# Moving the last norm's variance and one unscaling from VectorE to GpSimd in a small vision transformer

**Profile.** One profiled execution on the slowest core, in us unless ns is written; L12 is line 12 of the kernel. 1 busy time (PEld: TensorE's weight loads), 2 busy tenths in 40 slices (PEclk: granted clock), 3 DMA queues, 4 the chain that ended last, 5 costly groups with the idle time before them and its releaser, 6 DMA issues.

```text
span 117.9 us, 4347 instructions
## 1 busy us (share of the span) xinstructions
PE 101.1 (86%) x1650; PEld 73.4 (62%) x1655; DVE 90.5 (77%) x307; ACT 86.1 (73%) x221; POOL 76.8 (65%) x110
## 2 busy tenths in 40 slices
PE   5999999999999999999999998896989974683420
PEld 2359985987986789876688675774863522321210
DVE  5229798657569676596996897999989899997661
ACT  0408135599977896979868899897989988959540
POOL 6830019256257549767868926999999997957421
PEclk9999999999999999999999999999999999859555
DMA  3999999960000000000000000000000001111112
GB/s 137 250 273 267 236 286 233 333 162 3 0 6 0 0 0 3 6 0 6 0 6 6 8 6 0 6 6 8 0 6 0 3 0 39 33 33 33 33 33 67
DMA packets 5385, 7.44 MB, mean 63 GB/s; under 512 B 819, under 2 KB 3893, under 8 KB 5366
## 3 DMA queue, kind: packets, MB, share of 16 engines
q1 hardware_dynamic: 5106, 6.59, 21.3%
q10 hardware_dynamic: 260, 0.59, 1.7%
HBM read 6.39 MB, written 0.79 MB: 61 GB/s over the span
## 4 chain that ended last, share of the span: by engine, by line
PE 45%; POOL 27%; issue 12%; DVE 9%; ACT 4%; POOLq 1%; another core or an unknown queue 0%; DVEq 0%
PE ps L1386 14%; POOL RO L322 12%; PE ps L1341 6%; POOL st L327 5%; PE ps L1354 5%; POOL x_in L335 4%; PE ps L1443 3%; PE ps L1444 3%; POOL st L339 2%; DVE y L1114 2%; DVE st L1079 2%; PE ps L1453 1%; DVE yf L1074 1%; POOL st L343 1%; PE ps L1454 1%
## 5 line engine op out<-in xcount | busy, mean ns | idle before, releaser
L322 POOL TENSOR_TENSOR RO<-VO,neg_half 128x12 f32<-128x12 f32 x8 | 18.5, 2316 | 3.1 <-DVE VO L1042 3.1
L1386 PE MATMUL ps<-tokwT,xT 128*128 128x192 f32 x96 | 17.4, 329 | 0.0
L1386 PEld LDWEIGHTS ps<-tokwT,xT 128*128 128x128 f32 x96 | 15.5, 190 | 0.8 <-issue 0.3
L304 POOL TENSOR_TENSOR st<-st,neg_half 128x1 f32<-128x1 f32 x8 | 5.3, 664 | 12.7 <-ACT junk L462 12.7
L309 POOL TENSOR_TENSOR h<-st,half_pow 128x2 f32<-128x2 f32 x8 | 6.5, 816 | 10.6 <-DVE st L902 10.6
L1341 PE MATMUL ps<-fill 128*128 128x512 bf16 x29 | 10.4, 506 | 1.4 <-DVE fill L802 1.2
L335 POOL TENSOR_TENSOR x_in<-yf,gout_bc 128x512 f32<-128x512 f32 x8 | 10.4, 1299 | 0.7 <-DVE yf L1074 0.5
L327 POOL TENSOR_TENSOR st<-st,root_pow 128x3 f32<-128x3 f32 x8 | 7.2, 895 | 3.2 <-DVE st L1026 3.0
L1543 PEld LDWEIGHTS ps<-vaug,pT 32*32 32x32 f32 x768 | 7.4, 104 | 2.5 <-issue 1.9
L1543 PE MATMUL ps<-vaug,pT 32*32 32x17 f32 x768 | 8.2, 181 | 0.9 <-DVE vaug L1002 0.4
L628 ACT ACTIVATE x_in<-x_in,cst,st 128x512 f32<-128x512 f32 x8 | 6.5, 813 | 2.6 <-DVE st L1088 2.4
(11 more groups left out here) (249 smaller groups left out, 329.0 us busy)
## 6 DMA issues: line engine op xcount, KB each, us to landing
x_in<-in_x_dram SPq DMA_DIRECT2D x6, 512.0 KB, 9.6
win_s<-in_L_ffn_w_in_dram SPq DMA_DIRECT2D x1, 768.0 KB, 11.7
out_dram<-y SPq DMA_DIRECT2D x8, 96.0 KB, 1.6
tokw_a<-in_L_tok_W_dram ACTq DMA_DIRECT2D x1, 384.0 KB, 2.9
wr_a<-in_L_attn_Wqkv_dram SPq DMA_DIRECT2D x1, 288.0 KB
wout_a<-in_L_ffn_w_out_dram SPq DMA_DIRECT2D x1, 256.0 KB, 11.7
gout_bc<-in_L_ffn_g_out_dram SPq DMA_DIRECT2D x1, 256.0 KB, 5.7
tokw_b<-in_L_tok_W_dram ACTq DMA_DIRECT2D x1, 192.0 KB, 6.5
```

The costliest lines, as they stand in the source:

```text
L322: g.tensor_tensor(RO[:, t % 2, :], VO[:, t % 2, :], neg_half[:], ALU.pow).then_inc(s["ro"], 1)
L1386: ins = m.matmul(ps[:, 2 + t % 2, 0:D], xT[:, g, k, o:o + P], tokwT[:, k, :], start=(k == 0), stop=(k == KC - 1))
```

**Timings so far.**

- time, median of 3 runs: 119.48 us (119.47 to 119.58)
- profiled execution: 119.62 us, of which its span 117.9 us
- TensorE matmul busy: 101.1 us (86%)
- VectorE busy: 90.5 us (77%)
- ScalarE busy: 86.1 us (73%)
- GpSimd busy: 76.8 us (65%)

**Computes.**

```python
h = _layernorm_affine(patches @ W.T + b)                 # token norm
h = _layernorm(h + attention(h))                         # 12 heads, each with a norm of its own
def bitlinear(x, w, g):
    x_norm = x * rsqrt(mean(x * x) + 1e-6) * g
    x_q = activation_quant(x_norm)                       # scale 127 / max|x_norm| of the token
    return x_q @ weight_quant(w).T
up, gate = split(bitlinear(h, w_in, g_in))               # 512 each
f = bitlinear(silu(gate) * up, w_out, g_out)
h = _layernorm(h + f)                                    # the last norm
```

**Modification.** The variance of the last norm leaves VectorE's list for all eight tiles. GpSimd computes it with a tensor_scalar ahead of the power, waits for its own result, and then raises it. For tile 2 alone, the unscaling factor is computed on GpSimd too, between the roots of block 5 and the gain of tile 3; VectorE's `scale_mid(2)` signals a semaphore of its own for it. In VectorE's list one `undo_mid` and eight `last_var` go.

```diff
--- before.py
+++ after.py
@@ -162,7 +162,7 @@
             dq4 wti_mm wto_mm wia_ev wib_ev wo_ev temp
             s_mm p_done pv_mm sq_done vo ro an_done anT_mm anT_ev pr_mm z_done ss3
             ve3 s3 qs4 xr_done xqT_mm xqT_ev fg_mm fu_mm silu_f yf_done ms5 r5 yg_done qs5 yr_done
-            zT_mm zT_ev f2_mm z2_done nm_done ss6 ve6 r6 res_done""".split()
+            zT_mm zT_ev f2_mm z2_done nm_done ss6 mm5_2 dq5_2 r6 res_done""".split()
         s = {n: sem("s_" + n) for n in names}
 
         def low(buf, t):
@@ -338,8 +338,16 @@
                 pool.wait_ge(s["ms5"], t + 1)
                 g.tensor_tensor(c(t, A5, 2), c(t, MS5).to_broadcast([P, 2]), half_pow[:], ALU.pow).then_inc(s["r5"], 1)
 
+            def undo_mid(t):
+                pool.wait_ge(s["mm5_2"], 1)
+                pool.wait_ge(s["r5"], t + 1)
+                pool.wait_ge(s["s3"], t + 1)
+                g.tensor_scalar(c(t, DQ5), c(t, MM5), c(t, R5), c(t, S3), ALU.mult, ALU.mult).then_inc(s["dq5_2"], 1)
+
             def last_rstd(t):
-                pool.wait_ge(s["ve6"], t + 1)
+                pool.wait_ge(s["ss6"], t + 1)
+                pool.wait_ge(s["s3"], t + 1)
+                link(g.tensor_scalar(c(t, VE6), c(t, SS6), 1.0 / D, c(t, EV3), ALU.mult, ALU.add))
                 g.tensor_tensor(c(t, R6), c(t, VE6), neg_half[:, 0:1], ALU.pow).then_inc(s["r6"], 1)
 
             token_rstd(0)
@@ -397,6 +405,7 @@
             mid_roots(2)
             head_rstd(7)
             block_roots(5)
+            undo_mid(2)
             gain_mid(3)
             block_roots(6)
             mid_roots(3)
@@ -1081,11 +1090,24 @@
             def scale_mid(t):
                 dve.wait_ge(s["r5"], t + 1)
                 need("mx5", t)
-                tick(v.tensor_scalar(c(t, MM5), c(t, MX5), 1.0 / 127.0, c(t, A5), ALU.mult, ALU.max), "mm5", t)
+                ins = v.tensor_scalar(c(t, MM5), c(t, MX5), 1.0 / 127.0, c(t, A5), ALU.mult, ALU.max)
+                if t == 2:
+                    ins.then_inc(s["mm5_2"], 1)
+                else:
+                    tick(ins, "mm5", t)
 
             def inverse_mid(t):
-                need("mm5", t)
+                if t == 2:
+                    dve.wait_ge(s["mm5_2"], 1)
+                else:
+                    need("mm5", t)
                 v.reciprocal(c(t, QS5), c(t, MM5)).then_inc(s["qs5"], 1)
+
+            def need_dq5(t):
+                if t == 2:
+                    dve.wait_ge(s["dq5_2"], 1)
+                else:
+                    need("dq5", t)
 
             def undo_mid(t):
                 need("mm5", t)
@@ -1095,19 +1117,15 @@
                 dve.wait_ge(s["f2_mm"], t + 1)
                 if t >= 2:
                     dve.wait_ge(s["res_done"], t - 1)
-                need("dq5", t)
+                need_dq5(t)
                 v.scalar_tensor_tensor(out=z2[:, t % 2, :], in0=ps[:, 5, 0:D], scalar=c(t, DQ5),
                                        in1=y[:, t, 0:D], op0=ALU.mult, op1=ALU.add).then_inc(s["z2_done"], 1)
 
             def last_mean(t):
                 dve.wait_ge(s["f2_mm"], t + 1)
-                need("dq5", t)
+                need_dq5(t)
                 v.tensor_scalar(c(t, NM6), ps[:, 5, D:D + 1], c(t, DQ5), -1.0 / D,
                                 ALU.mult, ALU.mult).then_inc(s["nm_done"], 1)
-
-            def last_var(t):
-                dve.wait_ge(s["ss6"], t + 1)
-                v.tensor_scalar(c(t, VE6), c(t, SS6), 1.0 / D, c(t, EV3), ALU.mult, ALU.add).then_inc(s["ve6"], 1)
 
             def last_norm(t):
                 dve.wait_ge(s["r6"], t + 1)
@@ -1248,7 +1266,6 @@
             head_var(7)
             attn_add(5)
             scale_in(4)
-            last_var(0)
             inverse_in(4)
             last_mean(1)
             last_add(1)
@@ -1256,12 +1273,10 @@
             max_mid(2)
             attn_var(5)
             scale_mid(2)
-            last_var(1)
             inverse_mid(2)
             attn_add(6)
             swiglu(3)
             undo_in(4)
-            undo_mid(2)
             max_in(5)
             head_norm(7)
             gain_in(6)
@@ -1288,7 +1303,6 @@
             max_in(7)
             scale_mid(4)
             last_norm(1)
-            last_var(2)
             inverse_mid(4)
             swiglu(5)
             scale_in(7)
@@ -1307,7 +1321,6 @@
             max_mid(6)
             undo_mid(5)
             scale_mid(6)
-            last_var(3)
             inverse_mid(6)
             swiglu(7)
             last_norm(3)
@@ -1315,19 +1328,15 @@
             last_mean(5)
             undo_mid(6)
             max_mid(7)
-            last_var(4)
             scale_mid(7)
             inverse_mid(7)
             last_norm(4)
             last_mean(6)
             last_add(6)
-            last_var(5)
             last_norm(5)
             undo_mid(7)
-            last_var(6)
             last_add(7)
             last_mean(7)
-            last_var(7)
             last_norm(6)
             last_norm(7)
```

**Effect.** The edit cost 1.0% of the run time.

The kernel became slower: 120.97 us median of 6 runs (120.25 to 122.59) against 119.53 us of the kernel before in the same comparison. The ratio is 1.0103, 95% interval 1.0068 to 1.0137, so +1.2 us with 0.8 to 1.6 us in the interval. The forecast was 120.1 us, between 119.4 and 120.6.

What follows compares the result with a forecast made beforehand. GpSimd was taken as the bound from 84.6 us on. The sum was 119.48 + 0.6 (delay brought into the last tile) + 0.06 (variance on GpSimd at the end) = about 120.1 us, range 119.4 to 120.6.

Steps and rivals of the forecast that it cites:

- The bound: From 84.6 us on GpSimd limits the kernel, with no gap over 0.1 us in its timeline up to 98.6 us.
- the direction: Whole kernel: slower, at 120.1 us; chance 0.72 slower, 0.13 within 0.2%, 0.15 faster.
- the release: End of GpSimd's first last-norm power, started at 95.60 us, lets VectorE's first last norm start at 96.19 us.
- Both expected collisions: VectorE's last norms beside GpSimd's gains, one at 102.67 us, stay at 1.35 and 1.39 us; otherwise 0.37 us.
- The way to the other side: Tie at 102.67 and 102.70 us flips, last norm takes 0.37 instead of 1.39 us; near 119.2 us; faster: chance 0.15.
- The term ahead of the release: Unscaling 2 and variance 0 on GpSimd add about 0.55 us before 96.16 us; VectorE's last norm starts that much later.
- tile 2's variance ahead of the gain of tile 5: On GpSimd before gain 5, variance 2 adds up to 0.3 us, less the 0.13 us VectorE saves.
- The handover: At the end, sum of squares to power: 0.29 us with VectorE's variance, about 0.35 us on GpSimd; 0.06 us in the sum.

**Why the prediction was right in direction and too low.**

**The main cause.** GpSimd worked without a gap of more than 0.1 us up to the power that releases VectorE's first last norm, and the change put two more instructions into that queue. From the start of GpSimd's last head powers to the first last norm the kernel before took 6.51 us, the changed one 7.26 us and, with six fill matmuls (results never read) added on TensorE, 7.22 us: 0.71 to 0.75 us for one unscaling and one variance. Alone, the unscaling lengthened this stretch by 0.34 us beyond a head power that happened to run 0.15 us longer, and the variances alone lengthened it by 0.39 us; the two add up. VectorE's list hangs on that release, so the delay is passed on to the end. With only the variances of tiles 3 to 7 moved, which stand behind that release where GpSimd has idle time, the ratio to the kernel before was 0.9987 (0.9937 to 1.0036), while all eight cost 1.0074 (1.0030 to 1.0117). The two intervals just touch; that the place in the queue costs more than the number of instructions moved is shown by the starts in the traces. There, with the part of TensorE's clock taken off (told below), moving five variances lengthened what comes behind the release by 0.12 to 0.18 us and moving all eight by 0.26 to 0.34 us, against 0.71 to 0.75 us for the two instructions ahead of it.

**What held.** The bound, the direction and the release were read rightly from the chain of waits. VectorE's busy time fell from 90.5 to 88.7 us and bought nothing ahead of the release: it now stood idle 0.50 us in front of the first last norm. Both expected collisions stayed: the last norms of tiles 0 and 2 took 1.35 us and 1.25 us beside GpSimd's gain, where the others take 0.37 to 0.38 us. The way to the other side, in which the last norm of tile 2 goes ahead of the gain and the collision dissolves, came in none of the traces.

**The term ahead of the release was too small.** It was put at 0.55 us from a 0.247 us tensor_scalar of the same form and a wait of about 0.1 us. Measured: 0.30 us from the start of the unscaling to the next instruction, 0.35 us from the variance to the power (0.27 us and 0.08 us of wait), and about 0.08 us that the neighbours lengthened, in all 0.71 to 0.75 us. The 0.1 us had been read off an instruction that waits for a load (`l_gain`) and not for a result of GpSimd's own; that it was near the 0.08 us measured was luck.

**The sum left a term out.** The prediction named 0.3 us for tile 2's variance ahead of the gain of tile 5, less 0.13 us that VectorE saves, and then carried only "about 0.6 us" into the last tile instead of 0.55 + 0.17 = 0.72 us. The term was real. With the clock whole in both, the last norm of tile 2 started 6.49 us after that of tile 0 with the unscaling alone moved (103.10 - 96.61), and 6.67 us with everything moved and fills added (103.54 - 96.87): 0.18 us.

**The handover was counted once and came twice.** The prediction put the longer way through GpSimd at 0.06 us, for the last tile alone. In the same two traces the whole stretch from the first to the last last norm is 19.10 and 19.42 us. Of these 0.32 us, 0.18 us is the gain of tile 5. The last tile, from VectorE's addition of tile 7 to its last norm, took 2.18 us (113.53 to 115.71) and 2.24 us (114.05 to 116.29), so the 0.06 us was right: VectorE did the variance in 0.29 us from its start to the start of the power, GpSimd needs 0.35 us, and it was not quicker to begin. But tile 4 has the same handover on the path: from the last norm of tile 3 to that of tile 4 it took 3.02 and 3.09 us, another 0.07 us, and VectorE's addition of tile 6 stands behind that norm. A last 0.01 us lies between tiles 2 and 3.

With those sizes the sum is 119.5 + 0.73 + 0.18 + 0.14 = about 120.6 us, the upper edge of the range given, against 120.76 us by the ratio and 120.57 us as the median without the two longest executions. The step that failed is the sum of the delays and not the mechanism: it held 0.66 us where the traces show 1.05 us.

**What was not in the sum at all: TensorE's clock.** In the traced execution of the changed kernel the granted clock fell to half at 99.9 us, in that of the kernel before at 102.2 us. Ahead of the fall TensorE stood idle 1.76 us, before the change 1.38 us, because the transposes of tile 3 wait for VectorE's last addition of tile 2, which is behind the delayed last norm. It is tile 0's variance that widens this gap, for the unscaling delays TensorE's work ahead of the gap as well: with the variances alone moved the gap was 1.75 us and the clock fell at 99.1 us; with the unscaling alone it was 1.37 us and the clock stayed whole to 108.7 us. That the wider gap brings the early fall is not shown by this: with a gap of 1.37 or 1.38 us the clock fell at 102.2 or 102.3 us in two traces and not before 108 us in two others, and in the kernel before with fills in the gap it fell at 101.7 us.

The seventh swiglu (that of tile 6) then waited 0.55 us and started 1.15 us later than before, with the first last norm 0.86 us later. Most of this wait was taken up by the collision: tile 2's last norm ended 8.05 us after the start of tile 0's in the changed kernel and 8.04 us with fills and a whole clock, because it ends with GpSimd's gain. In the traces the low clock cost time mainly at the eighth swiglu, which followed the end of tile 2's last norm after 2.28 us with the clock whole, 2.33 us in the kernel before, 2.39 us in the changed one and 2.90 us in two other kernels where the products ahead of it ran at half clock. So of the 1.19 us between the two traced executions (119.62 and 120.81 us) 0.11 us lies ahead of all that was changed, 0.75 us between the last head powers and the first last norm, and 0.33 us behind it; of these 0.33 us the clock makes 0.06 us.

How much the clock makes in an average execution stays open, for there is one trace of each kernel. The times allow some tenths of a microsecond: with the six fill matmuls the ratio was 1.0063 (1.0031 to 1.0096) instead of 1.0103 (1.0068 to 1.0137), 0.5 us less, but the intervals overlap. The kernel before with the same fills took 119.28 us (0.9977, 0.9944 to 1.0009), so with fills in both the difference is 0.9 to 1.0 us instead of 1.2 us.

**The collision of the last norm with the gain.** "GPSIMD Engine Reference" of the Trainium skill, in its specifications, says that GpSimd shares its way into SBUF with VectorE and contends with VectorE instructions in a two-port mode or with two SBUF inputs. This case agrees in that the same last norm took 1.35 us beside the gain and 0.37 us without it; no run here changed the form of the instruction to test it, and none shows which of the two conditions it meets.

**What to carry to other kernels.**

Before work is moved off a busy engine, look at the receiving engine's queue up to its next release that someone waits for: if it has no gap there, the moved work is paid in full, even when that engine's busy share is lower over the whole span (here 65% against 77%). Moving five variances to places behind that release, where GpSimd had idle time, changed the time by less than could be measured (ratio 0.9987, 0.9937 to 1.0036); the part ahead of it cost 0.7 us for two one-column instructions. An extra wait that recurs in every tile counts once for each tile in which it lies on the path, not once at the end. Add the terms of a sum on the path one by one, and leave room in the range above it when the delay also lengthens idle time of TensorE.

**What the runs showed of the hardware that was not expected.**

In all eight traces the last norms of tiles 0 and 2 started 0.01 to 0.15 us after a gain of GpSimd did, and ended 0.11 to 0.13 us after that gain had ended; they took 1.25 to 1.39 us. The last norm of tile 3 started 0.16 or 0.17 us ahead of a gain and took 0.37 us, and that gain took 1.33 to 1.37 us where the others beside a last norm took 1.27 to 1.32 us. So a last norm that starts a little later behind the gain is shorter by as much and ends no later.

A one-column tensor_scalar of two operations on GpSimd took 0.27 us in most places, 0.34 to 0.36 us as the unscaling behind the block roots, and 0.44 to 0.46 us as the variance of tile 1 in each of the traces in which GpSimd did it. The granted clock of TensorE fell at different places in kernels whose TensorE work is the same: at 99.1, 99.9, 102.2 or 102.3, or only after 108 us. In the execution of the changed kernel it was also low (0.66 on average) from 75 to 80 us, ahead of all that was changed, and GpSimd's last head powers began 0.11 us later there than in the kernel before.
